# Router logits by token, ScalarE normalisation before attention, and a reordered first head pair

### What is the reference?

```python
x = x + 0.5 * ffn(layernorm(x))      # feed-forward 0
x = x + attention(layernorm(x))      # 16 heads, causal
x = x + 0.5 * ffn(layernorm(x))      # feed-forward 1, same weights

# ffn: 2 shared experts + 16 routed experts (256 -> 128 -> 256)
sh = einsum('ted,edh->th', gelu(xt @ Wsh_up), Wsh_down)
probs = softmax(xt @ W_router)                     # 16 logits a token
gate = top-2 of probs, the others 0
rt = einsum('ted,edh->th', gelu(xt @ Wrt_up) * gate, Wrt_down)

# attention: latent c_Q = x W_DQ^T, c_KV = x W_DKV^T (64 wide)
q = [c_Q W_UQ^T , rope(c_Q W_QR^T)] ; k = [c_KV W_UK^T , rope(x W_KR^T)]
w = softmax(causal(clip(q k^T, -80, 80)) / sqrt(192)) ; out = (w v) W_O^T
```

### What was edited?

- Router: the logits are made by token, 16 matmuls a half (stationary a tile of xT, moving the 32 columns of the split router), accumulated in ps1. The transposed logits, their copies on ScalarE and the `pick` matmuls and input are gone. Those of the first half stand before the second half's transposes. VectorE adds the high and low columns, and does `router_1` and `router_2` before `low(2)`; ScalarE's exponential of the logits stands before the GELU of unit 2. A warm-up of 16 matmuls now also precedes the second half's transposes in feed-forward 0 (8, as before, in feed-forward 1).
- Opening of attention: ScalarE normalises (scale `rstd`, bias `shift` = -mean * rstd) in place of VectorE. The first half's statistics are in two parts, of two tiles each, around the last `low` of feed-forward 0. One exponential of a single column stands ahead of attention's ScalarE work. `make_b` of both halves stands behind the first transposes, the warm-up of 16 matmuls before the second half's transposes is gone, and those transposes write ps0.
- First head pair: `high` and `query_low` of its second half, its rotary products and `keys_high(1)` stand in slots 0 and 1 of the pair, and several waits stand later.

```diff
-        def tr_ps(t):
-            return ps[3][:, t % 2, 0:D]
-
-        LOGITS = ps[3][:, 0, 0:NT * E_RT]
-
-        first_pair_ps = [ps[3][:, 0, :], ps[3][:, 1, :], ps[0][:, 0, :],
-                         ps[1][:, 0, :], ps[1][:, 1, :], ps[2][:, 1, :]]
+        def tr_ps(t, l=None):
+            return ps[0 if l == 1 and t >= HT else 3][:, t % 2, 0:D]
+
+        LOGITS = ps[1][:, 0, 0:NT * 2 * E_RT]
+
+        first_pair_ps = [ps[3][:, 1, :], ps[3][:, 0, :], ps[2][:, 0, :],
+                         ps[3][:, 1, :], ps[3][:, 0, :], ps[2][:, 1, :]]
...
-                def logits_T(half):
-
-                    w = slice(half * HALF, (half + 1) * HALF)
-                    for c in range(NC):
-                        for n, v in enumerate((xT_hi, xT_lo)):
-                            ins = nc.tensor.matmul(ps[3][0:2 * E_RT, half, :],
-                                                   wr_st[:, c, :, :].rearrange("p a e -> p (a e)"), v[:, c, w],
-                                                   start=(c == n == 0), stop=(c == n == 1))
-                    ins.then_inc(s["lT_done"], 1)
+                def logits(half):
+
+                    for t in range(half * HT, (half + 1) * HT):
+                        for c in range(NC):
+                            for n, v in enumerate((xT_hi, xT_lo)):
+                                ins = nc.tensor.matmul(LOGITS[:, t * 2 * E_RT:(t + 1) * 2 * E_RT],
+                                                       v[:, c, t * P:(t + 1) * P],
+                                                       wr_st[:, c, :, :].rearrange("p a e -> p (a e)"),
+                                                       start=(c == n == 0), stop=(c == n == 1))
+                    ins.then_inc(s["logits_done"], 1)
...
                 shared_up(0)
                 shared_up(1)
+                pe.wait_ge(wr_split, 1)
                 if f == 1:
-
-                    warm(WARM // 2, ps[0][:, 0, 0:P])
+                    pe.wait_ge(x_attn, NT)
+                logits(0)
+                warm(WARM // 2 if f else WARM, ps[0][:, 0, 0:P])
                 norm_T(2 * f, HT, NT)
                 pe.wait_ge(ln[2 * f]["xlo_ready"], NT)
-                pe.wait_ge(wr_split, 1)
-                logits_T(0)
-                logits_T(1)
+                logits(1)
                 shared_up(2)
                 down(0, 0, FIRST[0][0])
-
-                pe.wait_ge(s["lT_ready"], 2)
-                for t in range(NT):
-                    ins = nc.tensor.matmul(LOGITS[:, t * E_RT:(t + 1) * E_RT], lT[0:2 * E_RT, t * P:(t + 1) * P],
-                                           pick[0:2 * E_RT, :], start=True, stop=True)
-                ins.then_inc(s["logits_done"], 1)
                 shared_up(3)
                 down(1, 1, FIRST[1][0])
                 for n in range(2):
@@ -457,6 +454,8 @@
                     pe.wait_ge(w_cut[f], 2 * E_SH + 2)
                     pe.wait_ge(s["gelu_done"], n + 3)
                     up(n, E_SH, n)
+                    if n == 0:
+                        pe.wait_ge(s["lm_ready"], 1)
...
+                norm_T(1, 0, HT)
+                pe.wait_ge(fs[0]["x_done"], in_x(NU - 1))
                 make_b(0)
-                norm_T(1, 0, HT)
+                pe.wait_ge(fs[0]["x_done"], in_x(NU))
+                make_b(1)
                 pe.wait_ge(kvq_split, 1)
                 project(0)
-                pe.wait_ge(fs[0]["x_done"], in_x(NU))
-                make_b(1)
-                pe.wait_ge(alo_ready, 2)
-                warm(WARM, ps[2][:, 1, 0:P])
+                pe.wait_ge(kr_ready, 1)
                 norm_T(1, HT, NT)
 
-                pe.wait_ge(ln[1]["xlo_ready"], NT)
                 pe.wait_ge(staged, 1)
                 pe.wait_ge(cq_ready, 1)
-                unit(1, 0, first_pair_ps[1])
-                unit(0, 0, first_pair_ps[0])
-                pe.wait_ge(kr_ready, 1)
-                unit(2, 0, first_pair_ps[2])
+                for u in (1, 0, 2):
+                    unit(u, 0, first_pair_ps[u])
...
-                pe.wait_ge(kk_ready, 2)
                 for t in range(NT):
                     ins = nc.tensor.transpose(ps[2][:, 0, t * DL:(t + 1) * DL], kk[0:DL, t * P:(t + 1) * P],
                                               ident[0:DL, 0:DL])
                 ins.then_inc(v_done, 1)
-                pe.wait_ge(qn_done, 4)
-                pe.wait_ge(qc_done, 2)
                 scores(1, 0)
-                pe.wait_ge(v_ready, 1)
-                pe.wait_ge(klo_ready, 2)
...
+            def normalise_attention(half):
+
+                sc.wait_ge(shift_ready, half + 1)
+                for t in range(half * HT, (half + 1) * HT):
+                    if t >= HT:
+                        sc.wait_ge(ln[1]["xT_done"], t - HT + 1)
+                    nc.scalar.activation(xn[:, t % HT, :], x[:, t, :], ACT.Identity, bias=shift[:, t:t + 1],
+                                         scale=rstd[:, t:t + 1]).then_inc(ln[1]["xn_ready"], 1)
...
-                for half in range(2):
-                    sc.wait_ge(s["lT_done"], half + 1)
-                    nc.scalar.copy(lT[0:2 * E_RT, half * HALF:(half + 1) * HALF], ps[3][0:2 * E_RT, half, :]
-                                   ).then_inc(s["lT_ready"], 1)
+                sc.wait_ge(s["lm_ready"], 1)
+                nc.scalar.activation(r_e[:], r_l[:], ACT.Exp).then_inc(s["e_ready"], 1)
...
+                nc.scalar.activation(table[:, 0:1], ident[:, 0:1], ACT.Exp).then_inc(table_used, 1)
+                normalise_attention(0)
+                a_high(0)
+                norm_hi(1, 0)
+                a_high(1)
                 take_b(0)
-                norm_hi(1, 0)
-                queries_high(0)
                 take_b(1)
                 sc.wait_ge(alo_ready, 2)
                 sc.wait_ge(qr_split, 3)
                 stage(0, 0)
                 stage(1, 1)
+                normalise_attention(1)
+                queries_high(0)
                 norm_hi(1, 1)
+                nope(0, 0, first_pair_ps[0])
                 keys_high(0)
-                nope(0, 0, first_pair_ps[0])
                 high(0, 0, 0)
                 high(1, 1, 0)
                 queries_high(1)
-                keys_high(1)
                 expo(0, 0)
                 nope(0, 1, first_pair_ps[3])
-                high(2, 2, 0)
                 sc.wait_ge(v_done, 1)
                 nc.scalar.copy(vv[:], ps[2][:, 0, :].rearrange("p (t w) -> p t w", w=DL)).then_inc(v_ready, 1)
-                high(3, 3, 0)
                 expo(1, 1)
...
+                    if first and s == 0:
+                        high(2, 2, 0)
+                        high(3, 3, 0)
+                    if first and s == 1:
+                        keys_high(1)
...
-                    ve.wait_ge(s["logits_done"], 1)
-                    L = LOGITS.rearrange("p (t e) -> p t e", e=E_RT)
-                    step(nc.vector.tensor_reduce(r_m[:], L, AX.X, ALU.max))
-                    nc.vector.tensor_tensor(r_l[:], L, wide(r_m), ALU.subtract).then_inc(s["lm_ready"], 1)
+                    ve.wait_ge(s["logits_done"], 2)
+                    L = LOGITS.rearrange("p (t a e) -> p t a e", a=2, e=E_RT)
+                    step(nc.vector.tensor_copy(r_l[:], L[:, :, 0, :]))
+                    step(nc.vector.tensor_tensor(r_l[:], r_l[:], L[:, :, 1, :], ALU.add))
+                    step(nc.vector.tensor_reduce(r_m[:], r_l[:], AX.X, ALU.max))
+                    nc.vector.tensor_tensor(r_l[:], r_l[:], wide(r_m), ALU.subtract).then_inc(s["lm_ready"], 1)
...
-                for n, router in enumerate((router_1, router_2, router_3, lambda: None)):
-                    low(n + 1, n + 1)
-                    if n % E_SH == E_SH - 1:
-                        accumulate(n, n // E_SH, FIRST[n][1])
-                    router()
+                low(1, 1)
+                router_1()
+                router_2()
+                low(2, 2)
+                accumulate(1, 0, FIRST[1][1])
+                router_3()
+                low(3, 3)
+                low(4, 4)
+                accumulate(3, 1, FIRST[3][1])
...
-                        if last and m == 2 * RING - 2:
-                            late()
+                        if last and m in late:
+                            late[m]()
...
+            def shifts(half):
+                w = slice(half * HT, (half + 1) * HT)
+                nc.vector.scalar_tensor_tensor(out=shift[:, w], in0=mv[:, w, 0], scalar=-1.0, in1=rstd[:, w],
+                                               op0=ALU.mult, op1=ALU.mult).then_inc(shift_ready, 1)
+
+            def half_0_done(t):
+                ve.wait_ge(fs[0]["x_done"], in_x(HALF_DONE[0]))
+
+            def first_tiles_of_attention():
+
+                statistics_of(range(HT // 2), half_0_done)
+
             def first_norm_of_attention():
 
-                statistics(1, range(HT), lambda t: ve.wait_ge(fs[0]["x_done"], in_x(HALF_DONE[0])))
```

(75 more changed lines are left out.)

### What does the profiler show before the change?

How to read it: one execution, slowest core, us unless ns; L and a number is a source line. 1 busy time by engine, 2 the same in 40 slices (tenths; PEclk the granted TensorE clock), 3 DMA queues, 4 the chain that set the end, 5 groups by cost and what they waited for, 6 DMA issues and landing times.

```text
span 539.8 us, 8951 instructions
## 1 busy us (share of the span) xinstructions
PE 503.8 (93%) x2860; PEld 384.0 (71%) x2860; DVE 458.1 (85%) x975; ACT 241.3 (45%) x379; POOL 91.9 (17%) x86
## 2 busy tenths in 40 slices
PE   5598999999788999999999999999899889999995
PEld 5288999998566666666666666665488679999995
DVE  6758898988857798999999999999845669899986
ACT  2353444443246555555555555554400454444441
POOL 4573344330011000000000000000000014434310
PEclk9698999999898999999999999999999999999999
DMA  7911121000000000000000000000211001111002
GB/s 245 417 70 39 41 58 41 18 1 1 1 2 0 2 0 2 1 1 0 0 0 0 0 0 0 0 1 1 80 39 40 1 1 60 39 58 39 0 1 80
DMA packets 9242, 18.58 MB, mean 34 GB/s; under 512 B 1280, under 2 KB 3328, under 8 KB 9088
## 3 DMA queue, kind: packets, MB, share of 16 engines
q1 hardware_dynamic: 8928, 18.22, 10.1%
q10 hardware_dynamic: 288, 0.02, 0.0%
HBM read 17.20 MB, written 1.05 MB: 34 GB/s over the span
## 4 chain that ended last, share of the span: by engine, by line
PE 62%; DVE 27%; issue 7%; ACT 2%; DVEq 1%; DMA 0%; POOL 0%; ACTq 0%
PE ps L232 15%; PE ps L233 14%; PE ps L234 14%; PE ps L647 5%; DVE psum_acc L1075 5%; PE ps L534 4%; DVE q_lo L1040 3%; DVE qu L1034 3%; PE ps L377 2%; DVE pr L1054 2%; DVE x L937 2%; PE ps L542 2%; PE ps L515 2%; DVE pr L1050 1%; DVE psum_acc L1072 1%
## 5 line engine op out<-in xcount | busy, mean ns | idle before, releaser
L767 ACT ACTIVATE pr<-ps 128x1024 f32<-128x1024 f32 (+1 forms) x96 | 77.3, 812 | 95.9 <-PE ps L234 95.7
L937 DVE SCALAR_TENSOR_TENSOR x<-ps,g_now,x 128x256 f32<-128x256 f32 x256 | 105.9, 475 | 16.7 <-PE ps L234 16.5
L316 POOL TENSOR_TENSOR w_hi<-w_raw,ones 128x512 fp32r<-128x512 f32 x32 | 33.8, 1056 | 366.2 <-PE ps L234 361.2
L232 PE MATMUL ps<-w_hi,m_hi 128*128 128x256 f32 x288 | 82.1, 285 | 6.4 <-DVE m_lo L943 6.4
L234 PE MATMUL ps<-w_hi,m_lo 128*128 128x256 f32 x288 | 82.0, 285 | 0.0
L233 PE MATMUL ps<-w_lo,m_hi 128*128 128x256 f32 x288 | 82.0, 285 | 0.0
L534 PE MATMUL ps<-pr,vv 128*64 128x512 f32 (+3 forms) x384 | 73.0, 500 | 1.0 <-DVE pr L1050 0.7
L232 PE MATMUL ps<-q_hi,kk_hi 128*128 128x512 f32 (+1 forms) x192 | 70.8, 369 | 3.2 <-ACT qu L756 2.5
L693 ACT CAST m_hi<-mm 128x512 fp32r<-128x512 f32 x72 | 44.8, 622 | 59.9 <-PE ps L234 59.7
L687 ACT ACTIVATE mm<-ps 128x512 f32<-128x512 f32 x72 | 43.1, 598 | 58.7 <-PE ps L234 55.6
L233 PE MATMUL ps<-q_lo,kk_hi 128*128 128x512 f32 (+1 forms) x192 | 66.6, 347 | 0.0
(11 more groups left out here) (114 smaller groups left out, 760.1 us busy)
## 6 DMA issues: line engine op xcount, KB each, us to landing
w_raw<-in_ffn SPq DMA_DIRECT2D x36, 256.0 KB, 2.7
wo<-in_wo SPq DMA_DIRECT2D x1, 2048.0 KB, 13.9
x<-in_x SPq DMA_DIRECT2D x8, 128.0 KB, 2.8
out<-x SPq DMA_DIRECT2D x8, 128.0 KB, 1.8
uq<-in_uq SPq DMA_DIRECT2D x1, 512.0 KB, 6.5
uk<-in_uk SPq DMA_DIRECT2D x1, 512.0 KB, 7.3
qr<-in_qr SPq DMA_DIRECT2D x1, 512.0 KB, 8.1
qs<-in_qs SPq DMA_DIRECT2D x1, 512.0 KB, 8.6
```

What stands on the lines that cost most here:

```text
L232: nc.tensor.matmul(o, ah, bh, start=start, stop=False, skip_group_check=True)
L316: nc.gpsimd.tensor_tensor(w_hi[:, slot, :], w_raw[:, slot, :], ones[:, 0:1].to_broadcast([P, EW]), ALU.mult).then_inc(w_cut[f], 1)
L767: nc.scalar.activation(pr[:, s % NPB, :, 0:w], ps[s % 2][:, :, 0:w], ACT.Exp, scale=SCALE).then_inc(exp_done, 1)
L937: nc.vector.scalar_tensor_tensor(out=x[:, t, :], in0=unit_out(m, b), scalar=0.5 if j is None else g_now[:, t, j:j + 1], in1=x[:, t, :], op ...
```

### How long did it take before?

| | |
|---|---|
| median of 3 timed runs | 539.53 us (537.62 to 540.45) |
| the profiled execution's own time | 541.6 us |
| its span in the profile | 539.8 us |
| mean granted TensorE clock | 0.978 |
| PE / PEld busy | 503.8 us (93%) / 384.0 us (71%) |
| DVE (VectorE) busy | 458.1 us (85%) |
| ACT (ScalarE) busy | 241.3 us (45%) |
| POOL (GpSimd) busy | 91.9 us (17%) |
| chain that ended last | PE 62%, DVE 27%, issue 7%, ACT 2%, DVEq 1% |

### Did it help?

The edit saved 1.7% of the run time.

The changed kernel takes 530.47 us (529.51 to 531.48, 4 runs) against 539.99 us (537.62 to 542.13, 4 runs) of the kernel before, timed beside it. The ratio is 0.9829, 95% interval 0.9802 to 0.9856: between 1.4% and 2.0% faster, 9.5 us by the medians. The profiled execution of the changed kernel took 529.51 us, the fastest of its four, and that of the kernel before 541.6 us, slower than its median. So the two profiles lie 12.0 us apart in span, 2.5 us more than the medians, and that excess is no gain of the change.

What follows compares the result with a forecast made beforehand. The prediction saw gains in stretches where engines wait in a chain, not in long stages with TensorE busy: 539.5 us less 7 us (feed-forward starts) and 8.5 us (attention's opening) gives 524 us, range 517 to 532.

Steps and rivals of the forecast that it cites:

- the routers: Starts of both feed-forwards: router on VectorE starts about 5 and 2.5 us earlier, most reaching the end, together about 7 us.
- the opening of attention: Attention's opening: earlier second transposes, table load in idle time and first clip not waiting, 5 + 1.3 + 2.2, about 8.5 us.
- The second transposes: Attention's opening: 3.84 us warm-up and one product of weights go from ahead of them; near 149.5 us, about 5 us sooner.
- ScalarE's normalisation: Attention's opening: first normalisation starts some 3 us sooner on ScalarE, but VectorE's low parts still wait, so little is kept.
- The table load: Attention's opening: the 1.28 us load ahead of the first exponential moves into idle time, counted as 1.3 us.
- The second half's work inside the slots: First clip no longer waits for second half's queries; about 4 us of VectorE work returns in slots, partly hidden; 2.2 us.
- the lower clock: Without warm-up TensorE slows in opening and slots, router waits hold up the pipeline: 543 us; slower by over 0.5% chance 0.03.
- the logits of the first half: Feed-forward starts: one half's logits lie in TensorE's idle time; transposition 1 to 2 us later behind added logits and warm-up.

### Why was the prediction right, and where its sum was not?

The forecast was 524 us with a range of 517 to 532 us, from 539.5 us less 7 us for the routers and 8.5 us for the opening of attention. The kernel takes 530.47 us against 539.99 us: the direction and the range held, the range by 1.5 us, and the gain was 9.5 us where 15.5 us were forecast.

**Main cause of the measured gain: the opening of attention.** With its part of the change alone the kernel takes 532.56 us against 539.29 us, and with the router's part alone 539.64 us, no different from before. The opening's own stretch, from the products of the weights uk and uq (TensorE's first work for attention) to the fifth set of scores, falls from 42.26 us (40.50 us in another kernel with the same attention code) to 33.40 us, or to 34.59 us with the attention part alone. The forecast's 8.5 us lies in the 7.1 to 8.9 us of the changed kernel, but above the 6.7 us by which the attention part alone shortens the whole. Its pieces, each by a kernel with that piece alone undone or by the same marks:

- The second transposes, forecast about 5 us sooner since the warm-up of 16 products ahead of them (3.84 us) goes and one product of weights moves away. They come 3.6 to 5.2 us sooner after the uk and uq products (15.77 us, before 19.36 and 21.00 us), so the size nearly held. The warm-up's share is real: put back, the transposes come 3.4 us later, the opening is 2.7 us longer, and the kernel takes 532.98 us, 2.5 us more. But the moved product isn't free. Both products of the output weights (`make_b`) now stand in front of the projection and take 5.36 us, where they took 1.95 us each before, as the clock falls to 0.50 between 138 and 141 us. The projection starts 11.5 us after the uk and uq products instead of 9.5 us.
- ScalarE's normalisation, of which the forecast kept little. It made up for that. With the normalisation back on VectorE, the projection starts 13.7 us after the uk and uq products, the second transposes come 2.2 us later, the opening is 2.15 us longer, and the kernel takes 532.16 us, 1.7 us more. Without this term the transposes would have come 1.4 to 3.1 us sooner, and not 5, so that the forecast's 5 us nearly came out is in part luck.
- The table load, 1.3 us forecast: the load of 1.28 us now stands at 127.52 us, in ScalarE's idle time, and no other stands before the first exponential. No run undid this piece alone. The Trainium skill (ScalarE: Activation LUTs, What ACT_TABLE_LOAD costs) gives about 1283 ns for the load, and the trace agrees with 1.28 us. The Trainium skill (ScalarE: Activation LUTs, Table sets: the hidden batching unit) says that identity and copy are in every set, and here the copies and normalisations after 127.52 us indeed ran without another load.
- The second half's work inside the slots, 2.2 us forecast: mis-sized. Put back ahead of the slots, the kernel takes 529.89 us, no different within its interval, and the stretch is 0.9 us longer. About as much came from a wait that the forecast didn't name: TensorE no longer waits for a query copy before the second scores. First to second scores fell by 2.3 us (6.45 to 4.16 us), of which the table load is 1.28 us; the other 1.0 us is put down to that wait by the traces alone.

**The step that failed: the routers, 7 us.** The forecast took the router's earlier start on VectorE, 5 and 2.5 us, as gained time, since the shared units 2 and 3 wait for it. With the router's part alone the kernel gained nothing (539.64 us against 539.29 us), and on top of the attention part about 2 us (530.47 us against 532.56 us). The start did come earlier, by 6.8 us in the first feed-forward and, counted from its first unit, by 1.7 us in the second. But VectorE's idle time ahead of the router, 7.59 and 5.63 us, was never TensorE's. TensorE worked through all of it and waited for VectorE only 2.44 and 1.91 us, behind the router:

```profile
42.33 0.58 PE L232 MATMUL ps<-w_hi,m_hi 128*128 128x256 f32 x1 [2.44 <-DVE m_lo L943]
...
444.83 0.39 PE L232 MATMUL ps<-w_hi,m_hi 128*128 128x256 f32 x1 [1.91 <-DVE m_lo L943]
```

Of the first wait 1.1 us is left (0.49 and 0.62 us), and the second is gone. Waits of TensorE in the changed kernel (engine, line waited for: us in total, times, longest), 411 to 436 us:

```profile
PE ps L421 <- DVE xT_lo L902: 0.9, 1, 0.9
PE ps L388 <- DVE xT_lo L902: 0.8, 1, 0.8
```

Neither is for the router. But two things took the place of what went.

First, TensorE itself became the limit, at the lower clock. In the second feed-forward the granted clock was 0.50, which is 1.2 of 2.4 GHz, from 418 to 424 us, after the waits of 0.8 and 0.9 us during the second transposes and the first small logits products. With warm-up products put into those two waits the clock stayed at 1.00, and the stretch from the last `xT_lo` (the end of the second half's tiles) to the first copy of the gates took 15.06 us instead of 18.21 us. So 3.15 us of the router's gain went into the clock there. The kernel before took 19.24 us for the stretch, at full clock. At full clock the new order thus saves 4.2 us of it, and less the 1.8 us by which it delays the last `xT_lo` (below) that leaves 2.4 us, about the 2.5 us forecast for this feed-forward. In the second feed-forward the same fall stands behind the second transposes in all five traces with the new router and unfilled waits, and in neither of the two with the old router, where it fell later in one and not at all in the other. The Trainium skill (TensorE: Matmul & The Clock Gate, HAM oscillation) tells of a kernel whose TensorE returned to the lower clock at every wait for data. The trace agrees so far that here too the fall went once the waits were filled. The waits alone don't explain the fall, as the old router had the same two waits; whether it is the small products or the two together wasn't tried.

Second, the logits of the first half were put where TensorE was thought idle. In the second feed-forward it wasn't: 16 products of 0.11 us each stand in front of the warm-up, and from the first unit to the last `xT_lo` it takes 9.52 us instead of 7.74 us. The forecast did allow 1 to 2 us for this, but not the clock on top. In the first feed-forward the tiles came at 19.1 us and the added products ended just before the transposes at 20.46 us, so it cost little in this execution. The slack is gone, though. Of five other kernels with this order, two had the transposes at 20.3 and 20.7 us, with a first unit at 11.9 and 12.0 us. In the other three the first unit started at 12.2, 13.8 and 15.1 us, and the transposes at 22.1, 23.4 and 25.6 us; in all three the clock had fallen to 0.50 around 14 to 16 us, so it was not the later start alone. With the old order and a first unit at 13.4 us, at the lower clock too, they stayed at 20.1 us.

Why the first feed-forward kept only 1.0 to 1.5 of its 5 us stays open beyond that. The kernel before ran at 0.50 there as well (18 to 28 us), so the clock isn't new; in the changed kernel the router's operations took 9.46 us in the first feed-forward and 4.50 us in the second (last section), and no run changed that.

The forecast named the lower clock as the strongest way to a slower kernel, and put it in the opening and the slots. It did fall in the opening, but not in the slots, and the place where a run shows its cost (3.15 us) was one that the sum had booked as gain.

### What carries over to other kernels?

Where an engine waits in a chain, ask what it will be limited by once the wait is gone, and at which clock: here, in the second feed-forward, TensorE took over at 0.50 and kept 3.15 of the microseconds that the router had freed. Count as gain the wait of the engine that is busy all along (2.44 and 1.91 us here), and not the idle time of the one that waits beside it (7.59 and 5.63 us). Work put into idle time isn't free when the idle time depends on when its inputs start and at which clock they run; measure the slack in several executions. And price each wait in a reordered stretch on its own: the largest pieces here were a warm-up that had outlived its use (2.5 us), a tile written by the less busy engine (1.7 to 2.2 us) and, read from traces alone, a wait that stood earlier than it had to (1.0 us), not the work moved into the slots (0.9 us).

### What did the runs show of the hardware that had not been expected?

VectorE's small operations stretch while GpSimd works. The same 14 router operations took 9.46 us in the first feed-forward (25.87 to 35.33 us) and 4.50 us in the second (420.43 to 424.93 us), where GpSimd did nothing. One of 0.29 us took 2.15 us and ended just after the GpSimd operation that it lay beside (start, duration, engine, work):

```profile
32.85 2.15 DVE L918 TENSOR_TENSOR r_s<-r_a,r_k 128x128 f32<-128x128 f32 x1
...
32.43 2.43 POOL L357 TENSOR_TENSOR qw<-qs,qw 128x1024 fp32r<-128x1024 f32 x1
...
424.32 0.29 DVE L918 TENSOR_TENSOR r_s<-r_a,r_k 128x128 f32<-128x128 f32 x1
```

Of the 14, only operations with two tensor inputs from SBUF grew (0.58 to 2.15 us); the reductions, which read one, stayed at 0.28 and 0.29 us. It doesn't take DMA traffic: in the kernel before, an operation of the router grew in the second feed-forward too, beside a GpSimd operation and at a DMA share of 0.00:

```profile
442.02 1.01 DVE L919 TENSOR_TENSOR r_s<-r_s,r_s 128x128 f32<-128x128 f32 x1
...
441.71 1.17 POOL L316 TENSOR_TENSOR w_hi<-w_raw,ones 128x512 fp32r<-128x512 f32 x1 [273.76 <-PE ps L234]
```

TensorE waited only 0.49 and 0.62 us for VectorE behind the stretched operations; what they cost in all wasn't tried.

The lower clock comes and goes between executions of nearly the same code. The kernel before ran 144 to 148 us at 0.58 and 0.57, 172 to 174 us at 0.50 and 390 to 393 us at 0.51; the kernel with the router's part alone, which has the same attention code, kept 1.00 from 144 to 148 us. That is most of the 1.8 us by which their openings differ, and a trace of a single execution shouldn't be read to less than that.
